# A transformer block with routed attention: a separate order of work for each phase of the middle batches

**Profiler page.** One profiled execution on the slowest core, in us unless ns is written; L12 is line 12 of the kernel. 1 busy time (PEld: TensorE's weight loads), 2 busy tenths in 40 slices (PEclk: granted clock), 3 DMA queues, 4 the chain that ended last, 5 costly groups with the idle time before them and its releaser, 6 DMA issues.

```text
span 908.7 us, 22600 instructions
## 1 busy us (share of the span) xinstructions
PE 776.4 (85%) x8722; PEld 630.1 (69%) x8722; DVE 591.2 (65%) x1692; ACT 600.9 (66%) x1656; POOL 215.0 (24%) x274
## 2 busy tenths in 40 slices
PE   5776888899988998899988998889988898889776
PEld 2454666677767786677766786677766786667676
DVE  5786744885667655785667756785657756442655
ACT  3475575787667765687568766688558876487533
POOL 3113021112411133112511132212421132100335
PEclk8968799999999999999999999999999999989988
DMA  9310110200221001200121011200131011200100
GB/s 320 133 36 19 60 54 12 77 2 25 66 68 45 25 25 65 89 3 24 42 89 48 2 48 65 89 1 25 36 94 48 1 43 36 88 2 1 40 26 23
DMA packets 32874, 45.27 MB, mean 50 GB/s; under 512 B 3337, under 2 KB 28177, under 8 KB 32545
## 3 DMA queue, kind: packets, MB, share of 16 engines
q1 hardware_dynamic: 29648, 37.53, 12.4%
q0 software_dynamic: 2304, 6.29, 2.3%
q10 hardware_dynamic: 816, 0.00, 0.0%
HBM read 32.52 MB, written 14.97 MB: 52 GB/s over the span
## 4 chain that ended last, share of the span: by engine, by line
PE 60%; DVE 12%; ACT 8%; issue 5%; DMA 2%; POOL 1%; DVEq 0%; POOLq 0%; ACTq 0%; SPq 0%
PE ps_units L1152 24%; PE ps_y L1290 10%; PE ps_units L1210 6%; PE ps_units L1396 4%; PE ps_units L1379 3%; PE ps_units L1215 3%; PE ps_scores L1336 3%; PE ps_turned L1352 2%; PE ps_scores L1327 2%; ACT hid L1016 2%; ACT probs L1049 1%; DVE late L1678 1%; DVE hid L1628 1%; DVE hn L1611 1%; DVE loT L1678 1%
## 5 line engine op out<-in xcount | busy, mean ns | idle before, releaser
L1061 ACT ACTIVATE probs<-probs,row_inv 128x192 f32<-128x192 f32 (+2 forms) x384 | 146.4, 452 | 135.9 <-DVE row_inv L1666 135.9
L1049 ACT ACTIVATE probs<-ps_scores,row_min 128x192 f32<-128x192 f32 (+2 forms) x384 | 160.0, 427 | 14.9 <-DVE row_min L1657 8.1
L1152 PE MATMUL ps_units<-xT,wqkv 128*128 128x512 f32 x384 | 103.9, 409 | 17.3 <-DVE loT L1678 8.0
L1152 PEld LDWEIGHTS ps_units<-xT,wqkv 128*128 128x128 f32 x384 | 70.0, 191 | 40.9 <-issue 12.3
L1290 PE MATMUL ps_y<-wprojT,hid_parts 128*128 128x256 f32 x720 | 98.1, 287 | 0.0
L1290 PEld LDWEIGHTS ps_y<-wprojT,hid_parts 128*128 128x128 f32 x720 | 91.2, 190 | 6.2 <-issue 4.6
L1152 PE MATMUL ps_units<-h_parts,wfcT 128*128 128x512 f32 x336 | 90.8, 405 | 4.9 <-DVE h_parts L1569 2.2
L1379 PE MATMUL ps_units<-probsT,v 64*64 64x128 f32 x1008 | 51.1, 289 | 37.7 <-ACT full L971 10.0
L1049 ACT ACTIVATION_READ_ACCUMULATOR probs<-ps_scores,row_min 128x1 f32 x384 | 78.4, 204 | 0.0
L1152 PEld LDWEIGHTS ps_units<-h_parts,wfcT 128*128 128x128 f32 x336 | 59.8, 191 | 19.1 <-issue 9.3
L1352 PEld LDWEIGHTS ps_turned<-ident,probs 64*128 64x128 f32 x1280 | 48.0, 140 | 33.5 <-issue 28.5
(11 more groups left out here) (212 smaller groups left out, 1681.7 us busy)
## 6 DMA issues: line engine op xcount, KB each, us to landing
xa<-in_L_attn_x SPq DMA_DIRECT2D x8, 512.0 KB, 4.2
normed_rows<-hn SPq DMA_DIRECT2D x8, 512.0 KB, 2.9
lx<-in_L_attn_x SPq DMA_DIRECT2D x8, 512.0 KB, 3.9
hn<-routed_out SPq DMA_DIRECT2D x7, 512.0 KB, 3.9
routed_out<-zero_rows SPq DMA_DIRECT2D x14, 256.0 KB, 4.2
out_x<-hid SPq DMA_DIRECT2D x12, 256.0 KB, 2.2
gates_ab<-mod_rows SPq DMA_DIRECT2D x16, 128.0 KB, 3.9
full<-mod_rows SPq DMA_DIRECT2D x7, 256.0 KB, 4.2
```

The costliest lines, as they stand in the source:

```text
L1049: ins = act.activation(probs[:, n % 2, a, probs_columns(s, part)], ps_scores[:, part, a * SEL + lo:a * SEL + hi], ACT.Exp, bias=row_min[:, ...
L1061: ins = act.activation(rows, rows, ACT.Identity, scale=row_inv[:, n % 2, part, a:a + 1])
L1152: ins = pe.matmul(ps, w(wi, k, w_cols), a(ai, k, a_cols), start=(n == 0), stop=(n == 3 * KD - 1))
```

**Starting point.**

- time, median of 3 runs: 912.31 us (910.3 to 912.46)
- the profiled execution, time / span: 910.47 us / 908.7 us
- TensorE busy: 776.4 us (85%)
- ScalarE busy: 600.9 us (66%)
- VectorE busy: 591.2 us (65%)
- GpSimd busy: 215.0 us (24%)
- mean granted TensorE clock: 0.969

**Reference program.**

```python
h = _layernorm(x) * (1 + ca) + sa
x = x + ga * attn(h)      # light windowed attention + heavy routed attention
h = _layernorm(x) * (1 + cb) + sb
x = x + gb * ffn(h)
...
# attention, light:  softmax(q k^T) v over 3 windows, 8 heads, then @ wo_l
# attention, heavy:  argsort of x @ rt, the 256 best rows, rms norm, softmax(q k^T) v, @ wo_h, scatter
# ffn:  y = square(relu(x @ W_fc.T)) @ W_proj.T ; five steps of a threshold on y, spikes averaged
```

**Change tried.** The tables by slot become lists by phase that name every step, so that each engine can take `normalize`, `copy_pT`, the two halves of the exponential, `minimum`, `copy_out` and `invert` at its own place in each phase of the loop. The lists of the first and last iteration spell out the order that they had. In the loop the units also change places within their phase, `YA` is dealt as two halves `Y0` and `Y1` (two of the four row tiles each), and in phases 5, 6 and 8 TensorE makes the scores ahead of `attend`. The order in the loop before was, on ScalarE: `normalize`, `copy_pT`, first unit, `exp0`, second unit, `exp1`, the rest; on VectorE: `copy_out`, `minimum`, units and row stages, `invert`.

```diff
-SLOT_UNITS = {
-    0: [("V", 3), ("HT", 0)],
-    1: [("K", 1), ("HT", 1)],
-    2: [("HO", 0), ("HO", 1)],
-    3: [("LO", 3)],
-    4: [("K", 2)],
-    5: [("Q", 2)],
-    6: [("Q", 3)],
-    7: [("HV", 1)],
-    8: [("HV", 0), ("K", 3)],
-    9: [("Z3", 0), ("HK", 0), ("Z3", 1)],
-    10: [("FC", 0), ("HQ", 0)],
-    11: [("FD", 0), ("FC", 1)],
-    12: [("FD", 1), ("SR", 0), ("FC", 2), ("YA", 0)],
-    13: [("HK", 1), ("FD", 2), ("YA", 1), ("FC", 3)],
-    14: [("FD", 3), ("YA", 2), ("SR", 1), ("FC", 4), ("IX", 0)],
-    15: [("FD", 4), ("YA", 3), ("FC", 5), ("ZT", 0)],
-    16: [("FD", 5), ("HQ", 1), ("FC", 6), ("YA", 4)],
-    17: [("FD", 6), ("YA", 5), ("ZT", 1), ("FC", 7)],
-    18: [("YA", 6), ("NK", 0), ("NV", 2)],
-    19: [("LO", 0), ("FD", 7)],
-    20: [("IX", 1), ("YA", 7)],
-    21: [("NQ", 0), ("LO", 1)],
-    22: [("LO", 2)],
-    23: [("NV", 1), ("NV", 0), ("NQ", 1)],
-}
+PHASES = [
+    ["copy_out", "normalize", "copy_pT", "minimum", "gather", ("HT", 0), "exp0", ("K", 1), "exp1", ("HT", 1),
+     ("V", 3), "invert"],
+    ["copy_pT", "exp0", "normalize", "copy_out", "minimum", ("HO", 0), ("LO", 3), "stats1a", "invert",
+     ("HO", 1), "rstd1", "exp1", "stats1b"],
+    ["copy_out", "copy_pT", "minimum", "normalize", ("K", 2), "center_a", "center_b", "exp0", "modulate",
+     ("Q", 2), "invert", "exp1"],
+    ["copy_pT", "copy_out", "normalize", "exp0", "minimum", "exp1", "add", "stats3a", ("HV", 1), ("Q", 3),
+     "invert"],
+    ["normalize", "stats3b", "copy_out", "copy_pT", "exp0", "exp1", ("K", 3), "minimum", ("HK", 0), "norm3",
+     ("Z3", 0), "rstd3", ("HV", 0), ("Z3", 1), "invert"],
+    ["copy_pT", "copy_out", "normalize", "exp0", "exp1", "rstd2", "minimum", "stats2", "router0", ("FC", 0),
+     ("FD", 0), ("HQ", 0), "invert", "router1", ("FC", 1)],
+    ["copy_pT", "copy_out", ("Y0", 0), ("SR", 0), "minimum", ("FD", 1), ("FC", 2), "exp0", "normalize",
+     "exp1", ("Y1", 0), ("HK", 1), "compare0a", "compare0b", ("FD", 2), ("Y0", 1), ("FC", 3), ("Y1", 1),
+     "invert"],
+    ["normalize", "norm2", "minimum", "copy_out", "exp0", "spots0", ("Y0", 2), ("Y1", 2), ("SR", 1),
+     ("FC", 4), ("FD", 3), "exp1", "copy_pT", ("IX", 0), "compare1a", ("Y0", 3), ("Y1", 3), ("FD", 4),
+     ("ZT", 0), ("FC", 5), ("Y0", 4), "invert"],
+    ["copy_pT", "copy_out", ("HQ", 1), "exp0", "normalize", ("FD", 5), ("FC", 6), ("Y1", 4), "minimum",
+     "compare1b", "norm_rows", "spots1", "exp1", ("Y0", 5), ("FD", 6), ("Y1", 5), "invert", ("ZT", 1),
+     ("FC", 7)],
+    ["copy_out", "normalize", ("Y0", 6), ("Y1", 6), "minimum", "exp0", "exp1", "copy_pT", ("LO", 0),
+     ("NV", 2), ("NK", 0), "pick0", ("FD", 7), "invert"],
+    [("Y0", 7), "copy_pT", "exp0", "copy_out", "exp1", "normalize", "minimum", ("IX", 1), "y01", "invert",
+     ("LO", 1), "y02", "y03", "y04", ("Y1", 7), ("NQ", 0)],
+    ["copy_pT", "exp0", "copy_out", "y05", "minimum", "y11", "pick1", "normalize", ("NV", 0), ("NV", 1),
+     "exp1", "y12", "y13", ("LO", 2), "invert", "y14", "y15", ("NQ", 1)],
+]
...
+SCORES_FIRST = {
+    "loop": [5, 6, 8],
+    "first": [],
+    "last": [],
 }
...
-ROW_STAGES = {
-    3: ["stats1a"],
-    4: ["stats1b", "center_a"],
-    5: ["center_b", "modulate"],
-    6: ["add", "stats3a"],
-    7: ["stats3b"],
-    8: ["norm3"],
-    10: ["stats2", "router0"],
-    11: ["router1"],
-    12: ["compare0a", "compare0b"],
-    13: ["norm2", "spots0"],
-    14: ["compare1a"],
-    16: ["compare1b"],
-    17: ["spots1"],
-    20: ["y01", "y02"],
-    21: ["y03", "y04"],
-    22: ["y05", "y11", "y12"],
-    23: ["y13", "y14", "y15"],
-}
...
-POOL_SLOTS = {"rstd1": 5, "gather": 1, "rstd3": 7, "rstd2": 11, "norm_rows": 15, "pick0": 19, "pick1": 20}
...
-            def project(segment, b, i):
+            def project(segment, b, i, half=None):
...
-                pe.wait_ge(hid_high, n + 1)
-                pe.wait_ge(*low_made_of(segment, b, i))
+                if half != 1:
+                    pe.wait_ge(hid_high, n + 1)
+                    pe.wait_ge(*low_made_of(segment, b, i))
...
-                for t in range(tokens.start // P, tokens.stop // P):
+                for t in range(tokens.start // P, tokens.stop // P) if half is None else half_tiles(half):
...
-                ins.then_inc(hid_used, 1)
+                if half != 0:
+                    ins.then_inc(hid_used, 1)
...
             def iteration(segment, b, first=False, last=False):
                 for k in range(DUOS):
                     n = DUOS * b + k
-                    if not (last and k + 1 >= DUOS):
-                        scores(segment, b, n + 1, duo_slots(k + 1, last))
-                    units = slot_units(2 * k, first, last) + slot_units(2 * k + 1, first, last)
-                    for u in units[BANKS if first and k == 0 else 0:]:
+                    for u in phase_units(k, first, last)[BANKS if first and k == 0 else 0:]:
                         unit(segment, b, u)
                     turn(n, duo_slots(k, last))
+                    more, before = not (last and k + 2 >= DUOS), scores_first(k, first, last)
+                    if more and before:
+                        scores(segment, b, n + 2, duo_slots(k + 2, last))
                     if not (first and k == 0):
                         attend(segment, b, n - 1, duo_slots(k - 1, last), ps_units)
+                    if more and not before:
+                        scores(segment, b, n + 2, duo_slots(k + 2, last))
```

More of the change, by code:

```diff
@@ L113 @@
-TILE_HALVES = {"a": range(T // 2), "b": range(T // 2, T)}
-ROW_STAGES = {
-    3: ["stats1a"],
-    4: ["stats1b", "center_a"],
-    5: ["center_b", "modulate"],
-    6: ["add", "stats3a"],
-    7: ["stats3b"],
-    8: ["norm3"],
-    10: ["stats2", "router0"],
-    11: ["router1"],
-    12: ["compare0a", "compare0b"],
-    13: ["norm2", "spots0"],
-    14: ["compare1a"],
-    16: ["compare1b"],
-    17: ["spots1"],
-    20: ["y01", "y02"],
-    21: ["y03", "y04"],
-    22: ["y05", "y11", "y12"],
-    23: ["y13", "y14", "y15"],
-}
@@ L190 @@
-FIRST_WEIGHTS = [u for units in FIRST_UNITS.values() for u in units if u[0] in ("WF", "WP")]
+LAST_ORDER = [*range(LIGHT // 2), *range(LIGHT, SLOTS)] + [p * T + m for m in range(T) for p in (2, 3)]
+TILE_HALVES = {"a": range(T // 2), "b": range(T // 2, T)}
+PHASES = [
[7 more added lines that the diff above has]
+     "invert"],
[6 rows of a table added]
+     "invert"],
[12 rows of a table added]
+]
@@ new lines @@
+FIRST_PHASES = [
[7 rows of a table added]
+     "center_b", "rstd1", "invert"],
[14 rows of a table added]
+    ["normalize", "copy_pT", "copy_out", "minimum", ("NV", 0), "exp0", ("NV", 2), "exp1", "invert"],
+]
+LAST_PHASES = [
+    ["normalize", "copy_pT", "copy_out", "minimum", ("HT", 0), "exp0", ("HT", 1), "exp1", "gather", ("K", 1),
+     ("HQ", 0), "invert"],
+    ["normalize", "copy_pT", "copy_out", "minimum", ("V", 3), "exp0", ("HO", 0), "exp1", ("HO", 1), ("LO", 3),
+     "invert"],
[16 rows of a table added]
+     "invert"],
+    ["normalize", "copy_pT", "copy_out", "y11", "y12", "y13", "join", ("LX", 1), "y14", "add_half",
+     "stats_half", "y15"],
+]
@@ L193, with scores_first, phase_items @@
+FIRST_WEIGHTS = [u for items in FIRST_PHASES for u in items if u[0] in ("WF", "WP")]
+SCORES_FIRST = {
+    "loop": [5, 6, 8],
+    "first": [],
+    "last": [],
+}
+def scores_first(k, first, last):
+    return k in SCORES_FIRST["first" if first else "last" if last else "loop"]
 PROJECTED_AHEAD = [("NQ", 1), ("NV", 0), ("NV", 1), ("NV", 2)]
-def slot_units(slot, first, last):
-    return (FIRST_UNITS if first else LAST_UNITS if last else SLOT_UNITS).get(slot, [])
+def phase_items(k, first, last):
+    return (FIRST_PHASES if first else LAST_PHASES if last else PHASES)[k]
@@ L201, in slot_at, with phase_units @@
+def phase_units(k, first, last):
+    return [u for u in phase_items(k, first, last) if isinstance(u, tuple)]
 def slot_at(position, last):
@@ L211, in iteration_units @@
 def iteration_units(first, last):
-    return [u for s in range(SLOTS) for u in slot_units(s, first, last)]
+    return [u for k in range(DUOS) for u in phase_units(k, first, last)]
 SEGMENTS = {
@@ L226 @@
 }
-UNBANKED = ("FD", "YA")
+UNBANKED = ("FD", "YA", "Y0", "Y1")
 BANKED = {s: [u for u in units if u[0] not in UNBANKED] for s, units in SEGMENTS.items()}
@@ L881, in iteration @@
             def iteration(segment, b, first=False, last=False):
[L882 to L899, removed]
+                for k in range(DUOS):
+                    for u in phase_items(k, first, last):
+                        if isinstance(u, tuple):
+                            unit(segment, b, u)
+                        elif u in ("early0", "early1"):
+                            pick(segment, 0, int(u[-1]))
+                        elif u == "rstd1":
+                            rstd1(b + 1)
+                        elif u == "gather":
+                            spread(segment, b, b - 1)
+                        elif u == "rstd3":
```

(125 more changed lines are left out.)

**Estimate beforehand.** TensorE was taken to set the pace in the middle batches, its idle time bounding the gain at some 65 us. Terms of 4.0 us per batch made 24 us, halved to 12: 900 us, 885 to 914 in 8 of 10 cases.

**Effect.** The kernel now needs 2.7% less time.

The kernel after takes 887.3 us (median, 886.48 to 887.59), the kernel before, run beside it, 911.68 us. The ratio is 0.9733, 95% interval 0.9716 to 0.975: 24.4 us less.

The account below looks back on a forecast made before the run.

Parts of the forecast that it names:

- bound of 65 us: TensorE in six middle batches of about 101 us: the most a new order can give back, about 10.8 us in 100.
- I expect half of it to return as other waits: Middle batches: half of the 24 us comes back as other waits, since ScalarE and VectorE run in order; 12 us remain.
- the 4.0 us a batch that the prediction had summed: TensorE waits answered per middle batch: 0.8 for ReLU, 1.3 norm, 1.2 rows, 0.7 copies; 24 us in six batches.
- The term for the ReLU: Attention product waiting for the ReLU of the MLP chunk just made: about 0.8 of 1.7 us per batch saved.
- The term for the norm: Phase 7, norm's unit leaves the last place: 1.3 of the 1.7 us wait for its copy saved per batch.
- The half products: Half second products end phases 6 and 7 and begin phases 6 and 10; a half hides about 0.85 us.
- The terms for the routed rows: Phase 0, a value projection now follows the transposed routed rows: 1.2 of the 1.5 us wait saved per batch.
- for the copies of the sums: Fillers behind the attention product waiting for the sums to be copied out: 0.7 of 1.3 us per batch saved.
- The way to slower: Probability scaling behind exponentials delays their turning 0.7 us in four phases per batch: 17 us, near 917 us; slower 0.18.

**Why the prediction was right in its direction and wrong in its size.**

The prediction said that only waiting of TensorE in the middle batches can be won back, about 24 us of it by the waits that the new order answers, that half of this returns as other waits, and so 900 us. The measured time is 887.3 us. The direction, the place (23.5 us of the gain lie in the middle batches) and the range of 885 to 914 us held; the gain is 24.4 us and not 12. Its bound of 65 us held too, although a middle batch took 103.3 us and not the 101 it was worked out with.

- **The step that failed is "I expect half of it to return as other waits, because ScalarE and VectorE run in order too".** TensorE's idle time per middle batch fell from 10.73 to 6.20 us and the batch from 103.27 to 99.28 us: the 4.0 us a batch that the prediction had summed arrived whole, and with it 23.5 us in six batches. Other waits did come in, but each term of the sum had already been set below the wait it stood for (4.0 us for waits of 6.2); halving the sum again counted the same loss twice. That the sum came out to a tenth of a microsecond is luck, as its terms erred both ways.
- **The main cause of the measured outcome:** from the turning of the probabilities in phase 5 to that in phase 9, where the MLP is, TensorE no longer waits (3.68 us idle per batch before, 0.04 after), because ScalarE's and VectorE's lists, the fillers and the place of the scores fit one another there. That stretch went from 41.26 to 37.89 us and gives 3.37 of the 3.99 us per batch. No part does it alone. With the scores ahead of the product with the values in all cases, old fillers with old step places took 906.82 us, old fillers with new step places 925.4 us, new fillers with old step places 907.78 us, and both new 887.3 us; the stretch itself took 40.71, 41.63, 39.62 and 37.89 us.
- **The term for the ReLU was too small, and its reason was another.** The prediction put 0.8 us a batch on the wait of the product with the values for the ReLU of the MLP chunk just made. This wait, 1.30 us at the end of phase 5 and 0.37 at the end of phase 6, went altogether. The prediction credited a half product at the end of phase 6 and did not price the scores drawn ahead of the product with the values, which are TensorE work that needs neither of the two shared banks. A half at the end of phase 6 could not have hidden more than the 0.37 us there. With the scores put back behind that product in the kernel after, 2.0 us of waiting for the ReLU per batch returned and the kernel took 900.15 us: 12.9 us more, the most of the three single parts that were taken back.
- **The term for the norm (1.3 us a batch, by moving its unit from the last place of phase 7) was nearly right in size, and its reason held in part.** The wait of 1.67 us for the copy of that unit is gone. With the unit put back as the last filler the kernel took 895.66 us and a batch 1.0 us more, but only 0.5 us of the wait came back: the other changes had ended the rest of it.
- **The half products, of which the prediction said that one hides about 0.85 us, are worth 0.8 to 1.0 us a batch all together:** with whole products the kernel took 890.52 us, 3.2 us more, and its six middle batches 5.1 us more.
- **The terms for the routed rows (1.2 us) and for the copies of the sums (0.7 us) gave little net.** In phase 0 the wait of 1.48 us for the routed rows turned into one of 0.88 us for the copy of the value projection that now follows them, and the fillers of that phase wait 0.89 us, where they waited 0.61 us before. In phase 3 the wait of 1.06 us for the copy became one of 0.80 us at the filler that now stands first, which the trace puts down to no engine. The expected return did happen here. Not foreseen was that a wait of 0.77 us for the third norm in phase 4 would go. The whole stretch from phase 0 to phase 5 became 0.65 us shorter.
- **The way to slower was real, in another place.** The prediction feared that steps at new places would make the turning wait, to 917 us. New step places on the old fillers did take 925.4 us, but no wait of the turning is recorded: a filler waited for a key copy that stood behind the exponentials and the copy of the probabilities (1.28 us a batch), and the product with the values of phase 0 for the routed rows (2.1 us, before 1.5). The fall of the clock behind that second wait adds about 4 us in the kernel.

What the new fillers would bring with only ScalarE's or only VectorE's steps at their old places was not tried; the trace of new fillers with old step places puts waits of 2.1 and 0.8 us per batch on VectorE's work (in the first, VectorE itself stood 1.59 us waiting for GpSimd) and 0.6 us on the exponential of ScalarE.

**What to carry to other kernels.**

Where engines work through fixed lists, a new order is judged as a whole: sum, for each wait of the engine that sets the pace, what the new list puts in front of it and what it puts behind it, and where each term is already set below its wait, give a reason of its own for any discount of the sum; here there was none, and it was the miss. Work of the pacing engine that needs none of the contended buffers, here scores and half products, belongs where that engine waits for these buffers, and the producers of its inputs must then stand earlier in the other lists. The Trainium skill ("Perfetto Trace Analysis", under "Optimization Strategy") takes a gap that repeats on the engine that should be saturated as a possible sign of too few buffers; the traces fit this, since the waits of that stretch sat at the two shared banks; more banks were not tried. They also show that with the same two banks an order of work can close them in one stretch, from 3.68 to 0.04 us.

**What the runs showed of the hardware.**

A wait of about 2.1 us of TensorE amid dense work can cost more than itself. In the run with old step places and new fillers its granted clock fell to 0.50 (1.2 GHz in place of 2.4) behind that wait in two of six middle batches, in the run with new step places and old fillers in three of six, and such a batch took 1.1 to 1.6 us longer. In the other batches of these two runs the same wait was followed by no fall; what decides is not shown. In the middle batches of the kernel before, with waits of up to 1.7 us, and in those of the kernel after, with waits of up to 0.9 us, the granted clock is 1.00 throughout.
